# Second batch's causal steps: the middle chain's centring on ScalarE, VectorE pieces of two tiles, later weighings, three score banks to the last step

## Chip, cores and metric

The kernel runs on one core of one Trainium2 chip. The metric is the device time of one execution in microseconds (us); lower is better. The engines have their usual names: PE (TensorE), DVE (VectorE), ACT (ScalarE), POOL (GpSimd) and SP (SyncE, which issues most DMAs). They run side by side and meet at semaphores.

## What is computed

Two sequences (batches) of 1024 rows and 128 columns pass through four residual blocks: causal attention with 16 heads of 8, an int8 linear layer, a windowed attention with 16 heads of 64 that also sees 32 picked rows, and the same int8 linear layer again. Cut to what matters here:

```python
def _L0_attn_a_ref(x, W, b):                 # 16 heads of 8, causal over 1024
    qkv = jnp.einsum('btc,oc->bto', x, W) + b
    att = jnp.einsum('bhtd,bhsd->bhts', q, k) / math.sqrt(D)
    att = jax.nn.softmax(jnp.where(causal, att, -jnp.inf), axis=-1)
    return jnp.einsum('bhts,bhsd->bhtd', att, v)

def _xla_quantized_matmul(x2d, weight_q, weight_scale):      # "the linear layer"
    x_scale = jnp.maximum(jnp.max(jnp.abs(x2d), -1, keepdims=True), EPS) / 127.0
    x_q = jnp.clip(jnp.round(x2d / x_scale), -128, 127)
    return (x_q @ weight_q.T) * x_scale * weight_scale[None, :]

def _L0_attn_b_ref(x, ...):                  # 16 heads of 64, windows of 128
    h = x * jax.lax.rsqrt(jnp.mean(x * x, -1, keepdims=True) + EPS) * norm_w
    scores = h @ scorer_w + scorer_b
    _, idx = jax.lax.top_k(scores, 32)       # 32 rows that every window also sees
    ...

x = x + _L0_attn_a_ref(_layernorm(x), ...)
x = x + _L0_ffn_ref(_layernorm(x), ...)
x = x + _L0_attn_b_ref(_layernorm(x), ...)
x = x + _L0_ffn_ref(_layernorm(x), ...)
```

## The kernel before

The causal attention ("stage A") is worked in eight steps q = 0 to 7: batch q // 4, four heads each. In a step the following runs:

- **Maxima.** For each of 22 units k the PE forms scores of query rows (L1547) and adds the causal mask with one more matmul (L1550), in one of two turns of two PSUM banks (banks 0-1 and 2-3, `RING`). The DVE reduces a unit to row maxima (L944, `neg`), which frees the turn. The maxima of step q+1 are formed during step q. After the last unit the DVE splits the maxima into three bfloat16 parts (`split_maxima`), the PE transposes them (L1533, "rows"), the DVE copies them (L964, `nT`) and three DMAs put them under the queries (`load_rows`).
- **Scores and exponentials.** 38 units u: the PE forms transposed scores with the maximum taken off (L1570) in a bank of `SCORE_BANK`, the ACT takes the exponential (L1342, `probs`), and the POOL masks those units that touch the diagonal (L756). Three banks (4, 5, 6) take turns, but only two (4, 5) in step 7.
- **Weighings.** For 12 groups g the PE multiplies the probabilities with the values (L1591) into bank 7. It comes in pairs of groups. The ACT copies the sums (L1356), the PE turns them ("gather", L1606), the DVE divides (L978, L982) and the POOL adds to `xs` (L771).

Once step 3 is done, batch 0's attention is complete. Its linear layer, the norm of the next block, the scorer and the picking of 32 rows (items `("f", name, 0)`, "the middle chain" below) are slipped in between the instructions of steps 4 to 7, on all engines. Their names: `sa`/`sb` mean and variance of four tiles each, `rq` first guess of the root, `n1x`, `n2x` its steps on the POOL, `hi`/`lo` row extremes, `sz` the scale of quantisation, `zm` centring and scaling (`z`), `cl`/`rd` clip and round, `xt`/`xc` transpose, `mu` product, `ac` rescaling, `bi`/`ad` adding, `hn`/`xn` centring for the next block (`hn`, `xnb`), `hs` adding the latter, `ht`/`hc` transposing, `sc`/`sv` scorer, `t..` the top 32, `sp`, `hg`, `kg`, `vg` the picked rows' keys and values. From step 7 on, the projections q, k, v of the windowed attention ("stage B", 16 steps s, L1701 to L1783) begin, with scores `s0` to `s2`.

What stands where in each engine's row of instructions is set by planned times: every item gets a time from constants and tables, and each engine's list is sorted by it. Nothing is moved at run time; each engine works through its list and waits at semaphores.

```python
def f_time(offset):
    if offset >= TOP:
        return start_a(STEPS_A - 1) + 1.0 + offset - TOP
    return gather_time(GROUPS - 1) + 3.5 + 1.85 * offset
...
weighs = [done[UNITS_OF[g | 1][-1]] + SCORE_LAG + WEIGH_LAG for g in range(NG)]
...
SCORE_BANK = {(q, u): 4 + (q * NU + u) % (3 if q < STEPS_A - 1 else 2) for ...}
```

The planned length of a step is `STEP_A` = 30. A turn of the ring is taken again only when the unit two before it has been reduced, and score unit u waits for the exponential of the unit that had its bank before. `xt`, `mu`, `ht` and `sc` of batch 0 go through the maxima's ring too.

## Time and profile before

| | us |
|---|---|
| median of 3 runs | 646.08 |
| lowest and highest | 641.35, 646.37 |
| profiled execution, its own time | 650.13 |
| span of its trace | 648.4 |
| PE busy | 582.0 (90%) |
| DVE, ACT, POOL busy | 441.6, 396.4, 278.4 |

The trace is of one execution, which took 650.13 us; all times of its rows count from the first instruction. Between the trace's span and that execution's time lie 1.7 us. "Step q" below is the stretch from the start of the first exponential of step q to that of step q+1; step 7 ends with its last exponential. Line numbers are those of the kernel before; those of the changed kernel are higher by some.

### The profile page before, as it was taken

How to read it: one execution, taken by the hardware profiler on the slowest of the kernel's cores; microseconds unless marked ns; L12 is line 12 of the kernel's file. 1: busy time of each engine (PE TensorE's matmuls, PEld its weight loads, DVE VectorE, ACT ScalarE, POOL GpSimd, SP SyncE). 2: the span in 40 equal slices, each digit the busy share in tenths (PEclk: the TensorE clock that was granted, in tenths of full speed). 3: DMA queues.
4: the chain of work that ended last, by engine and by line, in shares of the span. 5: the costliest groups of instructions: out<-in, count | busy, mean ns of one | idle time of the engine just before them, and what ended most of it. 6: DMA issues, size and time to landing. Idle time of an engine off the chain costs nothing.

```text
span 648.4 us, 13279 instructions
## 1 busy us (share of the span) xinstructions
PE 582.0 (90%) x4824; PEld 361.2 (56%) x4824; DVE 441.6 (68%) x1248; ACT 396.4 (61%) x868; POOL 278.4 (43%) x508
## 2 busy tenths in 40 slices
PE   6787999999998898898999899799999999999974
PEld 3444444444342343333446777667777777777753
DVE  4877778777778678656537968359755757466564
ACT  3724666666665465456447777457766767767762
POOL 4776242313141733934012574955333244353451
PEclk9867999999998889968699999899999999999988
DMA  3330504173232220000000000000000000000000
GB/s 94 94 53 19 65 18 59 28 146 71 39 49 28 43 34 3 0 2 3 1 1 2 1 3 1 2 1 1 2 3 1 2 2 18 1 18 2 2 17 17
DMA packets 14565, 15.27 MB, mean 24 GB/s; under 512 B 2878, under 2 KB 10049, under 8 KB 14501
## 3 DMA queue, kind: packets, MB, share of 16 engines
q1 hardware_dynamic: 13951, 14.17, 12.0%
q8 instruction: 38, 0.62, 0.4%
q10 hardware_dynamic: 550, 0.26, 0.2%
q14 instruction: 26, 0.21, 0.1%
HBM read 3.67 MB, written 1.05 MB: 7 GB/s over the span
## 4 chain that ended last, share of the span: by engine, by line
PE 35%; ACT 12%; DVE 4%; POOL 3%; issue 3%; POOLq 0%; DVEq 0%; ACTq 0%
ACT pr L1411 5%; PE PS L1727 5%; PE PS L1742 4%; PE PS L1701 4%; PE PS L1783 4%; PE PS L1774 3%; PE PS L1591 3%; PE PS L1570 3%; PE PS L1765 2%; PE PS L1705 2%; ACT pT L1390 2%; ACT boT L1419 1%; DVE sums L1147 1%; POOL hn L808 1%; ACT pgT L1387 1%
## 5 line engine op out<-in xcount | busy, mean ns | idle before, releaser
L1342 ACT ACTIVATE probs<-PS 128x512 f32<-128x512 f32 (+1 forms) x304 | 158.0, 578 | 116.1 <-PE PS L1570 114.6
L944 DVE TENSOR_REDUCE neg<-PS 128x1 f32<-128x640 f32 (+7 forms) x176 | 172.6, 1025 | 56.3 <-PE PS L1550 55.9
L756 POOL TENSOR_SCALAR_AFFINE_SELECT probs<-probs 128x128 f32<-128x128 f32 (+2 forms) x176 | 61.0, 350 | 141.8 <-ACT probs L1342 137.6
L1547 PE MATMUL PS<-kst,qst 72*128 72x512 bf16 (+3 forms) x384 | 105.7, 354 | 14.0 <-DVE neg L944 6.4
L1570 PE MATMUL PS<-qst,kst 75*128 75x512 bf16 (+3 forms) x384 | 101.7, 344 | 4.6 <-ACT probs L1342 4.3
L1411 ACT ACTIVATE pr<-pr,nmin 128x160 f32<-128x160 f32 x256 | 86.8, 418 | 22.3 <-DVE nmin L1135 22.3
L1135 DVE CUSTOM_DVE_ANT_0 pr<-PS,masks 128x160 f32<-128x160 f32 x256 | 65.1, 319 | 35.2 <-PE PS L1727 34.9
L1591 PE MATMUL PS<-probs,va 128*16 128x512 f32 (+3 forms) x768 | 77.1, 519 | 4.3 <-POOL probs L756 4.3
L1547 PEld LDWEIGHTS PS<-kst,qst 72*128 72x128 bf16 x384 | 34.1, 103 | 65.7 <-DVE neg L944 28.5
L1147 DVE TENSOR_REDUCE sums<-pr 128x6 f32<-128x960 f32 (+1 forms) x48 | 49.9, 1039 | 28.4 <-ACT pr L1411 27.6
L869 POOL TENSOR_TENSOR prg<-pr,inv 128x192 f32<-128x192 f32 (+1 forms) x45 | 21.7, 482 | 92.7 <-DVE inv L1149 92.5
L870 POOL TENSOR_TENSOR pr<-pr,inv 128x768 f32<-128x768 f32 (+1 forms) x45 | 60.3, 1341 | 0.0
L1570 PEld LDWEIGHTS PS<-qst,kst 75*128 75x128 bf16 x384 | 32.1, 101 | 44.8 <-ACT probs L1342 21.8
L1550 PE MATMUL PS<-causal,identb 128*128 128x128 bf16 x256 | 56.2, 233 | 0.0
L1727 PE MATMUL PS<-kT,qT 64*128 64x160 f32 x512 | 44.3, 312 | 0.0
L1390 ACT ACTIVATE pT<-PS 128x512 f32<-128x512 f32 x64 | 36.1, 595 | 13.2 <-PE PS L1742 13.1
L1742 PE MATMUL PS<-ident,pr 128*128 128x128 f32 x256 | 39.0, 290 | 3.7 <-ACT pgT L1387 2.8
L1591 PEld LDWEIGHTS PS<-probs,va 128*16 128x16 f32 x768 | 17.7, 99 | 42.3 <-issue 22.7
L1727 PEld LDWEIGHTS PS<-kT,qT 64*128 64x128 f32 x512 | 36.2, 188 | 6.1 <-issue 5.2
L1774 PE MATMUL PS<-pT,vw 128*64 128x128 f32 x512 | 39.3, 288 | 0.3 <-ACT pT L1390 0.3
L1701 PE MATMUL PS<-wv,hT 128*128 128x512 f32 x64 | 32.1, 618 | 7.1 <-ACT kT L1400 7.1
L1705 PE MATMUL PS<-hT,wq 128*128 128x128 f32 x256 | 38.2, 295 | 0.0
(200 smaller groups left out, 882.0 us busy)
## 6 DMA issues: line engine op xcount, KB each, us to landing
qst<-parts SPq DMA_DIRECT2D x63, 64.0 KB
kst<-parts SPq DMA_DIRECT2D x63, 64.0 KB
out_dram<-xs SPq DMA_DIRECT2D x3, 256.0 KB, 2.2
...
```

The lines of the kernel that those rows point to most:

```text
L756: pool.affine_select(out=v, in_=v, compare_op=ALU.is_ge, fill=zero, base=0, pattern=[[0, nh], [1, P]], channel_multiplier=-1).then_inc(mas ...
L870: pool.tensor_tensor(pr[par][:, unit, 0:P], pr[par][:, unit, 0:P], over(inv[:, par, unit, None], [P, nh, P]), ALU.mult).then_inc(p_scaled, 1)
L944: dve.tensor_reduce(neg[:, q % 2, h0:h0 + nh, t], src, X, ALU.max, negate=True).then_inc(max_drained, 1)
L1135: ins = dve.tensor_tensor_reduce(pr[par][:, h0 + h], PS[:, slot + h % 2, KEYS * (h // 2):KEYS * (h // 2 + 1)], masks[at[0]][:, at[1]], 1.0 ...
L1342: act.activation(probs[:, at % PROB_SLOTS, 0:nh * wide], PS[:, SCORE_BANK[q, u], 0:nh * wide], ACT.Exp).then_inc(exped, 1)
L1411: ins = act.activation(pr[par][:, h], pr[par][:, h], ACT.Exp, bias=nmin[:, par, h:h + 1], scale=-1.0)
L1547: mm = pe.matmul(PS[:, bank, at:at + ws], qst[i][0:ROWS, h, P * t:P * (t + 1)], kst[i][0:ROWS, h, s0:s0 + ws], start=True, stop=not last_p ...
L1570: mm = pe.matmul(PS[:, bank, n * wide:(n + 1) * wide], kst[i][0:MROWS, h0 + n, P * j:P * (j + 1)], qst[i][0:MROWS, h0 + n, lo_:lo_ + wide] ...
L1591: mm = pe.matmul(PS[32 * h:32 * h + VCOLS, 7, lo_ - BANK * c:BANK], va[:, q // GROUPS, q % GROUPS, j, h], probs[:, s, (h % per) * wide:(h ...
L1727: mm = pe.matmul(PS[:, slot + half, KEYS * k:KEYS * (k + 1)], qT[rows, par, h0 // 2 + k], kT[rows, par, h0 // 2 + k], start=True, stop=True)
L1742: mm = pe.transpose(bank[:, P * r:P * (r + 1)], src, ident[:])
L1774: mm = pe.matmul(out_of(s, g, r), vw[:, s % 2, 4 * g + r], pT[:, 4 * g + r], start=False, stop=True, skip_group_check=True)
```

## The change

1. **Centring on ScalarE.** For batch 0, `zm` (8 tiles into `z`), `hn` (8 tiles) and `xn` (8 tiles into `xnb`) leave the POOL. The ACT makes them as `Identity(scale * x + bias)`, one tile each (`za`, `hb`, `xb`), with scale and bias read per partition. The bias, minus mean times scale, is a new small tile `shift`, which the DVE makes: one more instruction at the end of `sz`, and two in the new item `nb`. `za` waits for `sized`, `hb` and `xb` for `shifted`; `cl` becomes `cp` of two tiles and waits for `z_piece`.
2. **Pieces of two tiles on VectorE.** `sa1`, `sb1` (four tiles each) become `ma0` to `ma3` (two each), `sa2`, `sb2` become `mb0` to `mb3`, `cl0`, `cl1` become `cp0` to `cp3`. All of batch 0's items get new planned times, most of them later (tables `FIRST_F` and `PICKS_F` take the place of `f_time`).
3. **Weighings later.** `WEIGH_LAG` goes from 0.07 to 0.10 of a step, in all eight steps. A pair of weighings is placed one score unit later; weighings 8 and 9 of a step, which stood ahead of the next step's maxima unit 4 and score unit 0, come behind both. Copies, gathers and divisions move by about a unit too.
4. **Scores in three banks to the end.** Step 7 uses banks 4, 5, 6 like the others. The early items of batch 0 that used bank 6 (`sp`, `hg`, `kg`, `vg0`, `vg1`) share banks 0 to 3 with the first six projections, in turn. Stage B's first scores `s0` wait, as before, until banks 0 to 3 are all taken; that now includes `vg1`.
5. `PROLOGUE_B` goes from 15.5 to 14.0: the preparation of stage B's first step is placed 1.5 later within step 7.

```diff
-SCORE_LAG, WEIGH_LAG, TURN_LAG = 0.04, 0.07, 0.08
+SCORE_LAG, WEIGH_LAG, TURN_LAG = 0.04, 0.10, 0.08
-PROLOGUE_B = 15.5
+PROLOGUE_B = 14.0
...
+FIRST_F = {
+    "PE": [("xt", 37.0), ("mu0", 40.0), ("mu1", 43.0), ("ht0", 69.0), ("ht1", 71.5), ("sc0", 74.0), ("sc1", 76.0)],
...
+def f_items(engine):
+
+    items = [(gather_time(GROUPS - 1) + 3.5 + offset, "f", name, 0) for name, offset in FIRST_F[engine]]
+    items += [(start_a(STEPS_A - 1) + 1.0 + offset, "f", name, 0) for name, offset in PICKS_F[engine]]
...
-SCORE_BANK = {(q, u): 4 + (q * NU + u) % (3 if q < STEPS_A - 1 else 2) for q in range(STEPS_A) for u in range(NU)}
+SCORE_BANK = {(q, u): 4 + (q * NU + u) % 3 for q in range(STEPS_A) for u in range(NU)}
...
-    if _what == "f" and _at == 0:
-        place((_what, _name, _at), 6)
-    elif _what == "b" and _name in PROJECTIONS and _at == 0:
-        place((_what, _name, _at), PROJECTIONS.index(_name) % 4)
+    if _at == 0 and (_what == "f" or (_what == "b" and _name in PROJECTIONS)):
+
+        place((_what, _name, _at), _early % 4)
+        _early += 1
...
+                if name[:2] in ("ma", "mb"):
+                    k = int(name[2])
+                    if k == 0 and name[1] == "a":
+                        dve.wait_ge(added_y, GROUPS * (i + 1))
+                    if k == 0 and name[1] == "b":
+                        dve.wait_ge(f_added, 2 * (i + 1))
+                    chain(*[dve.bn_stats(raw[:, t], xs[:, i, t]) for t in (2 * k, 2 * k + 1)])
+                    chain(*[dve.bn_aggr(mv[:, i, t], raw[:, t]) for t in (2 * k, 2 * k + 1)])
+                elif name == "nb":
+                    dve.wait_ge(root_found, 2)
+                    for k in range(2):
+                        ins = dve.scalar_tensor_tensor(shift[:, 1 + k], mv[:, 0, :, 0], -1.0, roots[:, k], ALU.mult, ALU.mult)
+                    ins.then_inc(shifted, 1)
...
+                    if i == 0:
+                        chain(sizes(i, range(TILES)))
+                        dve.scalar_tensor_tensor(shift[:, 0], mv[:, 0, :, 0], -1.0, zi[:], ALU.mult, ALU.mult).then_inc(sized, 1)
...
+                if name[:2] in ("za", "hb", "xb"):
+                    t = int(name[2])
+                    which = ("za", "xb", "hb").index(name[:2])
+                    act.wait_ge(*((sized, 1) if which == 0 else (shifted, 1)))
+                    dst, by = ((z, zi), (xnb, roots[:, 0]), (hn, roots[:, 1]))[which]
+                    ins = act.activation(dst[:, t], xs[:, 0, t], ACT.Identity, bias=shift[:, which, t:t + 1], scale=by[:, t:t + 1])
...
-                    if i == 0:
-                        pe.wait_ge(exped, LAST_IN_BANK_6 + 1)
...
-                        pe.wait_ge(max_drained, COUNT["max", (STEPS_A - 1, NM)] + 1)
-                        pe.wait_ge(max_drained, COUNT["gather", (STEPS_A - 2, 0)] + 1)
...
+                if (what, name, at) == FIRST_EARLY:
+                    pe.wait_ge(max_drained, COUNT["gather", (STEPS_A - 2, 0)] + 1)
```

Three places show what moves. First the POOL at the end of step 4 (`L756` masks step 4's units 27 and on, `z` is the middle chain's). Before:

```order
L756 AFFINE_SELECT probs<-probs 128x128 x3
L800 TENSOR_SCALAR z<-xs,mv,zi 128x128 x2
L756 AFFINE_SELECT probs<-probs 128x128
L800 TENSOR_SCALAR z<-xs,mv,zi 128x128 x2
L756 AFFINE_SELECT probs<-probs 128x128 x3
L800 TENSOR_SCALAR z<-xs,mv,zi 128x128 x2
L756 AFFINE_SELECT probs<-probs 128x128
L756 AFFINE_SELECT probs<-probs 128x2x128
```

And in the changed kernel the same masks, behind the last step of the root:

```order
L395 TENSOR_TENSOR rstd<-root_y,root_a 128x8
L756 AFFINE_SELECT probs<-probs 128x128 x6
L756 AFFINE_SELECT probs<-probs 128x2x128 x2
L756 AFFINE_SELECT probs<-probs 128x512
L756 AFFINE_SELECT probs<-probs 128x128 x8
```

The eight centrings are gone from between the masks, and the last masks of the step stand in one run.

Second the ACT in step 6, from exponential 8 of the step on (`probs` are exponentials, `oT` is a copy of weighed sums, `hT` the scaled transpose `hc0`). Before:

```order
L1342 ACTIVATE probs<-PS 128x512 x7
L1356 ACTIVATE oT<-PS 128x512
L1342 ACTIVATE probs<-PS 128x512 x4
L1369 ACTIVATE hT<-PS,nw 128x512
L1342 ACTIVATE probs<-PS 128x512 x4
```

And in the changed kernel, from the same exponential on:

```order
L1366 ACTIVATE probs<-PS 128x512 x7
L1392 ACTIVATE hn<-xs,shift,roots 128x128
L1366 ACTIVATE probs<-PS 128x512
L1392 ACTIVATE hn<-xs,shift,roots 128x128
L1380 ACTIVATE oT<-PS 128x512
L1392 ACTIVATE hn<-xs,shift,roots 128x128
L1366 ACTIVATE probs<-PS 128x512
```

In this manner sixteen such pieces (`hn`, then `xnb`) now stand among exponentials 14 to 25 of step 6, the last two of them around `hc1`.

Third the DVE at the end of step 4 (`neg` are the maxima of step 5, then of step 6; `nT` copies the rows for the DMAs). Before:

```order
L956 TENSOR_TENSOR nparts<-nrest,nparts 128x32
L990 TENSOR_TENSOR size<-hi,mv 128x8
L990 TENSOR_TENSOR size<-mv,lo 128x8
L991 TENSOR_TENSOR size<-size 128x8
L992 TENSOR_TENSOR size<-size,rstd 128x8
L993 TENSOR_SCALAR scale<-size 128x8
L994 RECIPROCAL size<-scale 128x8
L995 TENSOR_TENSOR zi<-size,rstd 128x8
L964 COPY nT<-PS 96x128
L944 TENSOR_REDUCE neg<-PS 128x4 x2
L944 TENSOR_REDUCE neg<-PS 128x2 x3
```

And in the changed kernel:

```order
L959 TENSOR_TENSOR nparts<-nrest,nparts 128x32
L1061 TENSOR_REDUCE hi<-xs 128x4
L1061 TENSOR_REDUCE lo<-xs 128x4
L967 COPY nT<-PS 96x128
L947 TENSOR_REDUCE neg<-PS 128x4
L1061 TENSOR_REDUCE lo<-xs 128x4
L947 TENSOR_REDUCE neg<-PS 128x4
L993 TENSOR_TENSOR size<-hi,mv 128x8
...
L1067 SCALAR_TENSOR_TENSOR shift<-mv,zi 128x8
L947 TENSOR_REDUCE neg<-PS 128x2 x4
```

The scale (`sz`, eight instructions now) and one extreme have moved from ahead of the rows' copy to between the first maxima of step 6; two extremes stand ahead of the copy instead.

## Rows read from the trace of the kernel before

**Rows 1.** Steps 3 to 7: stretch, length, busy of PE, PEld, DVE, ACT, POOL; clock; DMA.

```profile
155.81:185.69 29.88, 29.11 (x235) 12.96 (x234) 23.14 (x30) 20.26 (x41) 8.21 (x23) 1.00 0.24 42
185.69:223.20 37.51, 32.56 (x234) 13.05 (x233) 29.11 (x59) 20.44 (x40) 16.54 (x43) 0.92 0.27 40
223.20:260.89 37.69, 34.07 (x251) 15.47 (x250) 29.82 (x61) 21.68 (x42) 14.95 (x38) 0.90 0.18 23
260.89:299.25 38.36, 35.11 (x218) 13.19 (x216) 24.62 (x32) 21.81 (x43) 24.59 (x49) 0.87 0.01 1
299.25:344.23 44.98, 40.45 (x257) 21.04 (x256) 24.28 (x65) 24.48 (x52) 8.62 (x23) 0.81 0.00 1
```

**Rows 2.** The same columns, for the four stretches of steps 4 to 7 at half clock.

```profile
203.40:206.80 3.40, 3.40 (x19) 0.64 (x17) 3.09 (x4) 0.26 (x1) 0.00 (x0) 0.50 0.00 0
220.50:230.70 10.20, 10.20 (x53) 4.88 (x46) 5.71 (x8) 4.02 (x8) 6.98 (x15) 0.50 0.53 68
275.10:285.30 10.20, 10.20 (x35) 4.15 (x37) 5.59 (x5) 5.62 (x10) 6.92 (x10) 0.50 0.01 2
302.40:319.50 17.10, 15.71 (x74) 7.76 (x74) 9.01 (x14) 8.41 (x17) 3.26 (x9) 0.50 0.00 1
```

**Rows 3.** Timeline, PE: start, us, instruction, idle time before it and who ended it.

```profile
198.78 0.55 PE L1547 MATMUL PS<-kst,qst 72*128 72x512 bf16 x2 [0.52 <-DVE neg L944]
...
203.24 0.48 PE L1547 MATMUL PS<-kst,qst 72*128 72x512 bf16 x1 [0.55 <-DVE neg L944]
...
220.21 0.65 PE L1591 MATMUL PS<-probs,va 128*16 128x384 f32 x4 [1.92 <-POOL probs L756]
...
255.27 0.28 PE L1547 MATMUL PS<-kst,qst 72*128 72x256 bf16 x1 [1.68 <-DVE nT L964]
...
269.52 0.52 PE L1591 MATMUL PS<-probs,va 128*16 128x384 f32 x4 [0.84 <-POOL probs L756]
...
274.64 0.41 PE L1591 MATMUL PS<-probs,va 128*16 128x128 f32 x8 [1.52 <-POOL probs L756]
...
303.01 0.50 PE L1570 MATMUL PS<-qst,kst 75*128 75x384 bf16 x1 [0.53 <-ACT probs L1342]
```

**Rows 4.** Timeline, POOL, step 4's end: a pair of centrings between masks.

```profile
218.34 1.57 POOL L800 TENSOR_SCALAR z<-xs,mv,zi 128x128 f32<-128x128 f32 x2
```

**Rows 5.** Timeline, DVE: maxima of step 3 and 4, the moments, rows' copy.

```profile
167.92 5.22 DVE L944 TENSOR_REDUCE neg<-PS 128x1 f32<-128x896 f32 x5 [0.46 <-PE PS L1550]
174.63 2.36 DVE L944 TENSOR_REDUCE neg<-PS 128x1 f32<-128x1024 f32 x2 [1.50 <-PE PS L1550]
...
185.41 1.23 DVE L944 TENSOR_REDUCE neg<-PS 128x2 f32<-128x1024 f32 x1 [1.49 <-PE PS L1550]
...
199.91 0.68 DVE L1045 TENSOR_REDUCE hi<-xs 128x4 f32<-128x512 f32 x1
...
212.82 0.16 DVE L990 TENSOR_TENSOR size<-hi,mv 128x8 f32<-128x8 f32 x1
...
214.01 0.22 DVE L964 COPY nT<-PS 96x128 bf16<-96x128 bf16 x1
...
252.36 0.86 DVE L1037 BATCH_NORM_STATS2 raw<-xs 128x6 f32<-128x128 f32 x4
253.26 0.38 DVE L1038 BATCH_NORM_AGGREGATE mv<-raw 128x2 f32<-128x6 f32 x4
```

**Rows 6.** Groups by shape, ACT: count, busy us, mean ns of one, idle before.

```profile
L1298 ACT ACTIVATE va<-PS 128x128 f32<-128x128 f32 x16 | 2.9, 297 | 0.0
...
L1371 ACT ACTIVATE hg<-PS,nw 128x128 f32<-128x128 f32 x2 | 0.7, 367 | 2.7 <-PE PS L1658 2.7
```

**Rows 7.** Timeline, ACT, step 3: exponentials and the idle time ahead of unit 22.

```profile
168.51 3.57 ACT L1342 ACTIVATE probs<-PS 128x512 f32<-128x512 f32 x7
173.98 2.72 ACT L1342 ACTIVATE probs<-PS 128x512 f32<-128x512 f32 x5 [1.91 <-PE PS L1570]
```

**Rows 8.** DMA issues: count, size of one, median us from issue to landing.

```profile
qst<-nT SPq DMA_DIRECT2D x24, 8.0 KB, 1.9
```

More of the change, by code:

```diff
@@ L144 @@
-F_POOL += [(f"xn{n}", 32.4 + 0.7 * n) for n in range(4)] + [(f"hs{n}", 35.6 + 0.8 * n) for n in range(4)]
-F_POOL += [("om", 47.0), ("kt0", 67.6), ("kt1", 77.0)]
-F_FIRST = {"xt": 18.5, "xc": 18.8, "mu0": 20.2, "ac00": 20.5, "ac01": 20.51, "mu1": 21.3, "ac10": 21.6, "ac11": 21.61,
-           "ad00": 21.1, "ad01": 21.8, "ad10": 22.5, "ad11": 23.4, "hc0": 36.3, "hc1": 37.8, "sv0": 39.8, "sv1": 41.8}
-AMONG_MAXIMA = ("xt", "mu0", "mu1", "ht0", "ht1", "sc0", "sc1")
+AMONG_MAXIMA = ("xt", "mu0", "mu1", "ht0", "ht1", "sc0", "sc1")
@@ L352 @@
 MISC_USES = list(_uses)
+FIRST_EARLY = min((n, bank, key) for key, (bank, n) in SPOT.items() if bank < 4 and n >= PROJECT_USES[bank])[2]
 FIRST_TURNED = min((n, key) for key, (bank, n) in SPOT.items() if bank == 4 and n >= PROJECT_USES[4])[1]
```

80 lines of the change are left out of this document (48 added, 32 removed).

## The prediction

> **What bounds the kernel now.** I read the page first, then stretches of whole steps, then the PE's timeline inside the long steps. The PE is busy for nine tenths of the span, but a busy share hides how fast it runs, so the steps come first. Step 3 takes 29.88 us with the PE busy for 29.11 at full clock, and steps 1 and 2 look the same: there the PE bounds, and nothing but less PE work would help. Steps 4, 5 and 6 take 37.51, 37.69 and 38.36 us and step 7 takes 44.98 [rows 1]. The middle chain adds little PE work to steps 4 to 6 (none in step 4), yet each is some 8 us longer. Two things fill the difference. The PE waits at named places: four times about 0.5 us, 2.06 in all, for the DVE's maxima in step 4; 1.92 us for a mask at step 4's end; 1.68 us for the rows' copy at step 5's end; 0.84 and 1.52 us for masks in step 6; and in step 7 for exponentials, nine waits of 4.4 us in all, of which 0.53 us at 303.01 is one [rows 3]. And after such waits the PE's clock is at its lower level, 1.2 GHz, for 3.4, 10.2, 10.2 and 17.1 us, together 40.9 us [rows 2]. Most matmuls take twice as long there, so up to 20 us of steps 4 to 7 are clock. Check on step 4: 29.9, plus 2.1 and 1.9 of waits, plus half of the 3.4 us and half of the 2.7 us of the second stretch that fall into it, is 37.0 against 37.51. Stage B, from about 353 us on, keeps its order, so it is taken as unchanged.
>
> **POOL's share.** The 24 centrings cost the POOL 0.79 us each, a pair 1.57 [rows 4], and stand between masks for which the PE waits. Without them the waits of 1.92, 0.84 and 1.52 us go: 4.3 us. What is late next there is the mask's own exponential, which is on time in step 3. The adds `ad10`, `ad11` now stand between masks 28 and 31 of step 5, but the weighing that needs those masks stands a unit later, so I cost them at nothing; without that cover they would cost some 0.7 us.
>
> **DVE's share.** A moments piece of four tiles took 252.36 to 253.64, about 1.3 us [rows 5]. One of two tiles has half the statistics but the same drain, about 0.78. In step 3 the DVE runs maxima 14 to 18 without a gap, 5.22 us for five, and gets 1.50 us of idle time ahead of unit 19 [rows 5]: DVE work put between 14 and 18 goes straight to the PE, work put behind 18 is absorbed. Before, 2.06 us got through there. Now `ma1` and `ma2` stand there, 1.56 us: gain 0.5. At step 4's end the scale of quantisation (212.82 to 214.01, 1.2 us, and one more instruction of 0.2) and one extreme (0.6 us, from an instruction of 0.68) come between the first maxima of step 6 [rows 5], about 2.0 us together. Maximum 4 needs the turn of maximum 2, and it now stands ahead of weighings 8 and 9, which gave the DVE 1.49 us of idle time ahead of it [rows 5]. So the cushion is gone just where the work was put: I charge 2.0 us of PE wait, bounds 0.5 (if the PE comes late anyway) and 3.0. At step 5's end two rescalings of 1.05 us stand ahead of the rows' copy where 2.6 us of moments stood: the wait of 1.68 goes, but `mb0` to `mb3`, four times 0.78 between maxima 1 and 6, cost about 1.2 through the same lost cushion, and `rd0`, `rd1` at 0.43 each among maxima 14 to 16 cost 0.9. Sum for the DVE: +0.5 − 2.0 + 1.7 − 1.2 − 0.9 = a loss of about 1.9 us.
>
> **ACT's share.** No row shows an ACTIVATE of 128x128 from SBUF with scale and bias both read per partition. Near ones, from PSUM: 297 ns with neither, 367 with one [rows 6]. A second operand at the price of the first makes 440; I allow up to 480, since the source is SBUF. Back to back, exponentials start every 0.5 us though one lasts 0.6 [rows 7], so a piece costs between 0.27 and 0.40 of ACT time; I take 0.35, nearer to the latter because it has the second operand. The eight `za` are 2.8 us over step 5's first nine exponentials, where the ACT of step 3 is idle for about that long in sum: I charge 0.4. The sixteen of step 6 are 5.6 us between exponentials 14 and 25. Step 3's ACT has 1.91 us of idle time in that place, ahead of unit 22 [rows 7], and the transposes `ht0`, `ht1` on the PE lengthen it by 1.8, of which `hc0`, `hc1` take 1.2 again. So 5.6 − 1.9 − 0.6 is about 3 us by which the ACT is late. Three banks of scores hide little of that. Charge 2.7, bounds 1.0 and 4.5.
>
> The Trainium skill weighs against this move: "ScalarE: Activation LUTs", sections "What ACT_TABLE_LOAD costs" and "Rules for kernel authors", prices each per-partition operand at about 93 ns above 186 + 0.833 per column, and sends adds and multiplies to VectorE. By it a piece is 0.48 us, or 0.39 behind another one (an estimate from that page), and the sum for step 6 would be 0.6 us dearer; the trace's 297 and 367 agree with it within 30 ns.
>
> **Three banks and step 7.** The waits for exponentials in the first part of step 7 (2.5 us in six waits, the one at 303.01 among them [rows 3]) go for the larger part: gain 2.0, bounds 0.5 and 3. Against this, score unit 0 of step 7 now stands ahead of weighings 8 and 9, and the three DMAs of the rows, issued 0.6 us apart, land 1.9 us after issue each [rows 8], so 3.2 us behind the rows' copy at best; the weighings (1.7 us) no longer cover that, so I charge 0.5. In steps 1 to 4 the same move leaves 0.1 to 0.6 us between the landing and the score unit, and I charge nothing; if it fails it costs 0.3 per step. `s0` now waits for `vg1` to be taken by the DVE, and the second step's projections come right behind `s2` and wait for the last exponential: together 1.0. `PROLOGUE_B` only moves the same items and is costed with them.
>
> **Sum of waits:** +4.3 − 1.9 − 0.4 − 2.7 + 2.0 − 0.5 − 1.0 = about 0. So the change doesn't remove idle time, it trades it: fewer waits of 1 to 2 us, more of 0.2 to 0.8. What it is worth is decided by the clock. The trace shows both sides. A run of four 0.5 us waits within 5 us was followed by half clock; so were 1.92 us, and 0.84 with 1.52, and three of 0.5 us in 3 us. The single 1.68 us of step 5 was not, nor the small waits in that step: its mean clock of 0.90 [rows 1] is explained by the 7.5 us of the second stretch alone. In the changed kernel the end of step 4 (about 2 us in 4 us) and the start of step 7 are likely to be followed by half clock, the ACT's stretch in step 6 may be, and steps 5 and 6 are mostly free of it. I take 16 us at half clock in place of 40.9, one stretch of about 10 and one or two short ones. That gives back 25 / 2 = 12.5 us.
>
> 650.1 − 12.5 is 637.6 for an execution like the profiled one. That one was 4 us above the median of 646.08, so the forecast for the median is **634 us**.
>
> **The rivals.**
> *All clean:* none of the new waits lowers the clock. Then 40.9 / 2 = 20.4 us come back: 650.1 − 20.4, less 4, is 625.6. For it: the waits are shorter. Against: step 7 has little PE work per exponential.
> *The clock doesn't care:* it falls about as often, at other places, since the PE still waits as long in sum. Then only 0 to 3 us are gained: 643 to 646. For it: step 7's 17.1 us at half clock followed three waits of only 0.5 us. The Trainium skill, "TensorE: Matmul & The Clock Gate", section "HAM oscillation — how this bites in real kernels", says this of banks that are cycled between groups of matmuls: short idle times alone make the clock fall again and again. The trace agrees at 302.4 us.
> *The ACT becomes the bound (slower):* with 0.40 us and more per piece, sixteen pieces and thirteen exponentials need 13 us and more, where the PE has 11. PE waits of 0.3 us per unit then follow each other over the whole stretch, the clock stays low from step 6 into step 7, and with the losses at their upper bounds (3.0 + 4.5 in place of 2.0 + 2.7) and some 55 us at half clock, it is 650.1 + 2.8 + 7, less 4, about 656. It decides from about 0.45 us per piece on.
> *Not what it says:* the pieces wait for `shift` because the root comes late on the POOL; `nb` then blocks the DVE's maxima for 1 us. It would cost 1 to 2 us and is within the forecast's range.
>
> **How the numbers follow.** Forecast (628 to 640) 0.53; all clean 0.15; the clock doesn't care 0.25; ACT bound 0.07. About 1% is what a measurement of this kernel can tell from no change, that is 639.6 and 652.5. Faster: 0.53 × 0.95 + 0.15 + a tenth of 0.25 = 0.68; slower 0.05; same the remaining 0.27. The range from 624 to 646 leaves out the ACT case and the ends of the others, 0.15 to 0.2.
>
> **What the profile after would show.** Right: no PE wait for L756's masks in steps 4 to 6; step lengths of about 34, 34 and 35 us and step 7 below 39; half clock for 10 to 20 us before stage B. A piece on the ACT of 0.44 to 0.48 us; a PE wait of 1 to 2 us at step 4's end ahead of maximum 4 or beside it. Steps 1 to 3 at 29.9 ± 0.3. Stage B the same length. Wrong: if step 6 is longest, the ACT price was the failing term; if half clock is still about 40 us, the clock was; if stage B's first steps take longer, I missed the cost of the moved preparation.

## The result, and the profile after

The changed kernel takes **641.58 us** (median of 20 runs, 638.33 to 644.01) against 646.33 for the kernel before (20 runs, 640.93 to 650.35): ratio 0.9921, interval 0.9898 to 0.9944. That is 0.8% faster, where 1.9% was forecast. Its profiled execution took 640.23 us (span 638.5, mean clock 0.961) against 650.13 (648.4, 0.936), so the profiled pair differs by 9.9 us and the medians by 4.8. That gap is part of the answer below. In three of the experiments a few executions took over 1.5% longer than the fastest of the same kernel; the medians leave these out, and the counts say how many executions are left.

Steps 3 to 7 of the kernel after, in the columns of [rows 1]:

```profile
155.08:185.53 30.45, 29.43 (x237) 12.95 (x233) 23.18 (x30) 20.62 (x41) 8.22 (x24) 1.00 0.25 41
185.53:219.39 33.86, 30.13 (x237) 12.91 (x233) 29.67 (x60) 21.28 (x41) 10.84 (x36) 1.00 0.26 40
219.39:255.41 36.02, 32.33 (x253) 14.25 (x249) 28.06 (x49) 24.20 (x48) 13.75 (x31) 0.95 0.23 31
255.41:293.36 37.95, 32.67 (x221) 11.96 (x217) 25.63 (x46) 27.42 (x59) 13.24 (x39) 0.94 0.01 2
293.36:335.11 41.75, 36.91 (x257) 19.85 (x249) 23.82 (x58) 22.80 (x49) 7.98 (x23) 0.89 0.01 1
```

Steps 4 to 7 are 149.58 us long, before 158.53. The PE's idle time in them (length less busy time) is 17.5 us, before 16.3: as forecast, it hardly changed. The PE's busy time fell by 10.2 us, and the reason is the last column but two. At half clock (again four stretches, as in [rows 2], but short ones) are now 17.0 us instead of 40.9. If matmuls take twice as long there, half of the difference, 12.0 us, is given back (an estimate). The busy time fell by less, since a step now has 0.3 us more of it from another cause (29.11 and 29.43 in step 3). The four stretches:

```profile
237.30:240.70 3.40, 3.40 (x18) 1.37 (x20) 1.88 (x2) 2.11 (x3) 0.00 (x0) 0.50 0.00 0
274.80:278.20 3.40, 3.40 (x16) 0.60 (x18) 1.22 (x1) 3.25 (x8) 0.00 (x0) 0.50 0.00 0
291.90:298.70 6.80, 6.05 (x32) 1.37 (x36) 5.50 (x8) 2.17 (x4) 1.57 (x6) 0.50 0.01 1
312.40:315.80 3.40, 3.40 (x16) 2.90 (x14) 2.53 (x6) 1.35 (x3) 0.00 (x0) 0.50 0.00 0
```

But steps 1 to 3, which the change was not costed to touch, went from 29.88 to 30.45 us each. The PE's timeline, against [rows 3], shows the new waits: one small one that comes in every step (178.43), and those of the long steps.

```profile
178.43 0.39 PE L1605 MATMUL PS<-qst,kst 75*128 75x512 bf16 x1 [0.32 <-ACT probs L1366]
...
218.35 0.39 PE L1582 MATMUL PS<-kst,qst 72*128 72x512 bf16 x1 [1.70 <-DVE neg L947]
...
272.14 0.39 PE L1605 MATMUL PS<-qst,kst 75*128 75x512 bf16 x1 [0.68 <-ACT probs L1366]
...
274.26 0.39 PE L1605 MATMUL PS<-qst,kst 75*128 75x512 bf16 x1 [0.86 <-ACT probs L1366]
...
292.65 0.61 PE L1605 MATMUL PS<-qst,kst 75*128 75x512 bf16 x1 [1.89 <-DMA qst<-nT]
...
310.98 0.40 PE L1686 MATMUL PS<-indexf,ones 1*128 1x32 f32 x2 [1.87 <-DVE indexf L1110]
```

No wait for a mask is left (4.3 us in [rows 3]). In their place stand 1.70 us for a maximum behind the quantisation's scale, 1.54 us for exponentials behind ACT's pieces, 1.89 us for the rows' transfer (issue to landing 1.9 us, as in [rows 8]) and 1.87 us for the index of the first picks. ACT's pieces, by shape, as [rows 6]:

```profile
L1392 ACT ACTIVATE z<-xs,shift,zi 128x128 f32<-128x128 f32 x8 | 4.0, 499 | 0.1
L1392 ACT ACTIVATE xnb<-xs,shift,roots 128x128 f32<-128x128 f32 x8 | 3.9, 502 | 0.0
L1392 ACT ACTIVATE hn<-xs,shift,roots 128x128 f32<-128x128 f32 x8 | 3.9, 496 | 0.0
```

### The profile page after: what moved, and what is told of

The parts are those of the page before. It is cut to its first block, busy times and chain, and to the rows that moved or that the text cites. A ratio compares the mean times of both kernels' runs of the same rounds, so it can differ in the third digit from the quotient of the medians.

```text
span 638.5 us, 13291 instructions
## 1 busy us (share of the span) xinstructions
PE 570.0 (89%) x4824; PEld 354.4 (56%) x4824; DVE 443.3 (69%) x1253; ACT 405.4 (63%) x892; POOL 259.9 (41%) x484
## 4 chain that ended last, share of the span: by engine, by line
PE 55%; DVE 19%; ACT 15%; issue 5%; POOL 4%; DMA 1%; SPq 0%; POOLq 0%; DVEq 0%; ACTq 0%
PE PS L1626 10%; DVE neg L947 8%; PE PS L1582 7%; PE PS L1605 6%; ACT pr L1446 5%; PE PS L1758 5%; PE PS L1773 4%; PE PS L1732 4%; PE PS L1814 4%; PE PS L1805 3%; PE PS L1796 2%; ACT pT L1425 2%; PE PS L1736 2%; PE PS L1585 1%; ACT boT L1454 1%
## 5 line engine op out<-in xcount | busy, mean ns | idle before, releaser
L756 POOL TENSOR_SCALAR_AFFINE_SELECT probs<-probs 128x128 f32<-128x128 f32 (+2 forms) x176 | 60.1, 344 | 147.8 <-ACT probs L1366 143.7
L1582 PE MATMUL PS<-kst,qst 72*128 72x512 bf16 (+3 forms) x384 | 101.6, 342 | 14.3 <-DVE neg L947 8.7
L1626 PE MATMUL PS<-probs,va 128*16 128x512 f32 (+3 forms) x768 | 74.8, 509 | 0.0
L1582 PEld LDWEIGHTS PS<-kst,qst 72*128 72x128 bf16 x384 | 31.7, 100 | 56.5 <-DVE neg L947 30.3
L1585 PE MATMUL PS<-causal,identb 128*128 128x128 bf16 x256 | 54.4, 227 | 0.0
L1736 PE MATMUL PS<-hT,wq 128*128 128x128 f32 x256 | 36.9, 287 | 0.3 <-ACT probs L1366 0.3
```

The costliest lines, as they stand in the source:

```text
L756: pool.affine_select(out=v, in_=v, compare_op=ALU.is_ge, fill=zero, base=0, pattern=[[0, nh], [1, P]], channel_multiplier=-1).then_inc(mas ...
L1582: mm = pe.matmul(PS[:, bank, at:at + ws], qst[i][0:ROWS, h, P * t:P * (t + 1)], kst[i][0:ROWS, h, s0:s0 + ws], start=True, stop=not last_p ...
L1585: mm = pe.matmul(PS[:, bank, at + ws - P:at + ws], identb[:], causal[:], start=False, stop=True)
L1626: mm = pe.matmul(PS[32 * h:32 * h + VCOLS, 7, lo_ - BANK * c:BANK], va[:, q // GROUPS, q % GROUPS, j, h], probs[:, s, (h % per) * wide:(h ...
```

## The experiments

Each ratio is to the kernel before, run beside the experiment on the same chip. The experiments ran on four chips, and before's median was between 647.4 and 649.0 there. "Theory A", "B" and "C" are those of the expectation above each result. "Base" below is the changed kernel with weighings at 0.07.

**1. The weighings alone.** Edit on the changed kernel:

```
-SCORE_LAG, WEIGH_LAG, TURN_LAG = 0.04, 0.10, 0.08
+SCORE_LAG, WEIGH_LAG, TURN_LAG = 0.04, 0.07, 0.08
```

> The changed kernel, with the weighings back at their old lag (0.07 in place of 0.10), all else as changed. In the trace after, steps 1 to 3 are 30.45 us long, before they were 29.88; score unit 30 waits 0.32 us for an exponential in each step. Theory A, the later weighings cost 0.5 to 0.6 us in each of seven steps, a term that the prediction set to nothing: steps 1 to 3 return to 29.9, and the time is 3 to 4 us below the changed kernel's 641.6, so about 638, unless masks come late again. Theory B, the longer step has another cause (three tables, placement of other work): steps 1 to 3 stay at 30.4 and the time stays within 1 us of 641.6. Theory C, the later weighings are what hides the masks and exponentials of steps 4 to 7: waits for masks (line 756) come back, with half clock behind them, and the time is 645 or more.

636.68 us (6 runs), ratio 0.9832 (0.9801 to 0.9863). Steps 1 to 3 are 29.9 again, step 7 is 35.5. Theory A holds, and the gain of 4.9 us is larger than its 3 to 4. The timeline of the PE shows how: the weighings, 1.91 us, again stand between a score unit and the next, and are the cover for the exponential that frees the bank; at 178.18 there is no wait, where after has the 0.32.

```profile
175.82 0.59 PE L1605 MATMUL PS<-qst,kst 75*128 75x512 bf16 x2
176.34 1.91 PE L1626 MATMUL PS<-probs,va 128*16 128x512 f32 x16
178.18 0.55 PE L1605 MATMUL PS<-qst,kst 75*128 75x512 bf16 x2
```

The wait for the rows' transfer is gone too, since weighings 8 and 9 cover it again, and with it step 7's half clock. Step 4 pays: it is 35.71 us instead of 33.86, with waits of 0.47 and 0.91 us at the rows' copy and 6.8 us at half clock behind them. Steps 4 and 7 of this kernel:

```profile
184.87:220.58 35.71, 32.59 (x235) 13.90 (x234) 29.97 (x60) 21.33 (x43) 10.45 (x35) 0.90 0.27 40
...
295.71:331.24 35.53, 31.70 (x245) 17.44 (x247) 23.39 (x58) 22.87 (x49) 7.93 (x23) 1.00 0.01 2
```

**2. The same number on the kernel before:**

```
-SCORE_LAG, WEIGH_LAG, TURN_LAG = 0.04, 0.07, 0.08
+SCORE_LAG, WEIGH_LAG, TURN_LAG = 0.04, 0.10, 0.08
```

> The kernel before, with one number changed: weighings at lag 0.10 in place of 0.07. Theory A (later weighings cost 0.57 us per step by themselves): steps 1 to 3 become about 30.45, and the time is about 3 us above that of before, so 649, less what the later weighing saves in waits for masks in steps 4 to 6 (up to 4.3 us of waits and some half clock), so 644 to 650. Theory B: steps 1 to 3 stay at 29.9. Theory C (the later weighings are what ends the waits for masks, not the relieved POOL): the waits of 1.92, 0.84 and 1.52 us for masks are gone here too, and the time is 642 or less.

644.0 us (10 runs), ratio 0.9957 (0.9926 to 0.9988): here the later weighings gain. Steps 1 to 3 are 30.44 (Theory A's 0.57 us each), but the waits for masks fall from 4.3 us in three to 1.7 in two. So the number has a price per step everywhere and part of its return where masks are late. The rest of the return is not there: step 5 is 42.0 us long (before 37.7), while step 7 is 4.7 us shorter than before. In it the PE is idle for longer, 6.4 us instead of 4.5, but only 1.4 us are at half clock instead of 17.1. Why the clock held there stays open.

```profile
295.83:336.12 40.29, 33.91 (x257) 17.89 (x249) 25.83 (x67) 24.49 (x52) 9.25 (x24) 0.98 0.00 1
```

**3. Two banks in step 7 of the changed kernel.**

```
-SCORE_BANK = {(q, u): 4 + (q * NU + u) % 3 for q in range(STEPS_A) for u in range(NU)}
+SCORE_BANK = {(q, u): 4 + (q * NU + u) % (3 if q < STEPS_A - 1 else 2) for q in range(STEPS_A) for u in range(NU)}
```

> The changed kernel, with two banks of scores in step 7 as before, in place of three. The prediction gave three banks 2.0 us of waits (0.5 to 3), and step 7's half clock fell from 17.1 to 6.8 us or so, worth 5 us more. Theory A, the third bank carries the shorter step 7 (41.75 against 44.98): step 7 is 44 to 45 us long again and the time is 643.5 to 646. Theory B, step 7 is shorter for other reasons (fewer waits before it): step 7 stays at 42 to 43 and the time within 1 us of 641.6.

645.2 us (8 of 12 runs), ratio 0.9951 (0.9913 to 0.9989): Theory A. Step 7 is 44.45 us at a mean clock of 0.81, as [rows 1] has it, against 41.75 at 0.89; its idle time is no longer than with three banks.

```profile
293.52:337.97 44.45, 40.17 (x255) 19.80 (x249) 24.21 (x59) 23.61 (x49) 8.08 (x23) 0.81 0.00 1
```

**4. The centring on ACT alone, on the kernel before**, at the old places of POOL's pieces; the functions as in the change's diff:

```
+ON_ACT = [(f"za{n}", 8.8 + 0.4 * n) for n in range(TILES)] + [(f"hb{n}", 30.6 + 0.35 * n) for n in range(TILES)]
+ON_ACT += [(f"xb{n}", 33.4 + 0.35 * n) for n in range(TILES)]
...
+    extra = ON_ACT if table is F_ACT else [("nb", 30.2)] if table is F_DVE else []
+    first = [x for x in table if x[0][:2] not in ("zm", "hn", "xn")] + extra
```

> The kernel before, with one part of the change alone: the centring of the middle chain for the second batch goes from POOL to ACT as 24 pieces of 128x128 and one shift on DVE, everything else (four-tile moments, places, lag 0.07, banks) as before. Theory A, the relief of POOL is what ends the mask waits and most of the half clock in steps 4 to 6: no PE waits of 1.9, 0.84 and 1.5 us for masks, steps 4 and 6 are 1.5 to 3.5 us shorter each, step 7 stays at about 45, and the time is 641 to 643. Theory B, the ACT pieces take back what POOL gives (exponentials late in step 6): step 6 is 38 or longer and the time is within 1 us of before. Prices: a piece 0.49 us, 0.38 from start to start.

645.2 us (12 runs, 637.8 to 647.1), ratio 0.9933 (0.9895 to 0.9971). All three waits for masks are gone, and 2.3 us for exponentials in five waits have come. Step 6 is 33.2 us long, step 4 however 39.0, with 13.6 us at half clock. By the waits this is Theory A. The time lies between the two theories: 2.1 us below before's median of 647.4 on that chip, or 4 by the ratio, whose interval leaves 2 to 7.

**5. Eight of ACT's pieces back on POOL** (base):

```
-    + [(f"xb{n}", 68.0 + 0.6 * n) for n in range(TILES)] + [("hc0", 69.6), ("hc1", 72.1)],
+    + [("hc0", 69.6), ("hc1", 72.1)],
...
+    + [(f"xn{n}", 63.5 + 1.5 * n) for n in range(4)]
```

> The first experiment's kernel (changed, weighings at 0.07, 636.68 us) with eight of ACT's 24 pieces, the xb ones of step 6, taken back to POOL as four pairs of 1.57 us. In step 6 of that kernel the PE waits 1.5 us in four pieces for exponentials behind ACT's pieces (score units 18 to 21), where the prediction charged ACT 2.7. Theory A, ACT's pieces are what makes step 6 the longest (38.7): without eight of them these waits fall to 0.7 or less, step 6 is 1 to 2 us shorter, time 634.5 to 636. Theory B, the waits come from the hb pieces, which stay, or masks become late on POOL again: step 6 within 0.5 us or longer, time 636.5 to 639.

640.44 us (6 runs), ratio 0.9885 (0.9822 to 0.9948). The waits at score units 18 to 21 are 1.3 us, against 1.5: Theory B by the waits, since the `hb` pieces stand just ahead of them. Step 6, 37.65 us, lies within the base's own two (37.5 and 38.7). The total, above what either theory gave, doesn't judge the edit: step 5, in which no instruction differs from the base, was 40.4 us instead of 36.4, with 13.6 us at half clock instead of 3.4, of it 6.8 from 245.7 on.

**6. The whole centring back on POOL** (base; two-tile moments, banks and places as changed, but for the clipping pieces `cp`, which stand 0.5 to 3.5 us later and wait for all of `z`, and for `nb`, which is gone):

```
-    + [(f"cp{n}", 24.0 + 2.5 * n) for n in range(4)] + [("rd0", 33.0), ("rd1", 34.5), ("ac00", 40.6), ("ac01", 40.61), ("ac10", 43.6), ("ac11", 43.61)]
-    + [(f"mb{n}", 48.5 + 2.0 * n) for n in range(4)] + [("rq2", 56.0), ("nb", 61.5), ("sv0", 74.6), ("sv1", 76.6)],
-    "ACT": [(f"za{n}", 21.0 + n) for n in range(TILES)] + [("xc", 37.5)] + [(f"hb{n}", 62.5 + 0.6 * n) for n in range(TILES)]
-    + [(f"xb{n}", 68.0 + 0.6 * n) for n in range(TILES)] + [("hc0", 69.6), ("hc1", 72.1)],
-    "POOL": [("n11", 12.0), ("n12", 13.5), ("n13", 15.0)] + [(f"bi{n}", 29.5 + 2.0 * n) for n in range(4)]
+    + [(f"cp{n}", 27.5 + 1.5 * n) for n in range(4)] + [("rd0", 33.0), ("rd1", 34.5), ("ac00", 40.6), ("ac01", 40.61), ("ac10", 43.6), ("ac11", 43.61)]
+    + [(f"mb{n}", 48.5 + 2.0 * n) for n in range(4)] + [("rq2", 56.0), ("sv0", 74.6), ("sv1", 76.6)],
+    "ACT": [("xc", 37.5)] + [("hc0", 69.6), ("hc1", 72.1)],
+    "POOL": [("n11", 12.0), ("n12", 13.5), ("n13", 15.0)] + [(f"zm{n}", 20.5 + 1.5 * n) for n in range(4)] + [(f"bi{n}", 29.5 + 2.0 * n) for n in range(4)]
...
+    + [(f"hn{n}", 61.5 + 1.3 * n) for n in range(4)] + [(f"xn{n}", 67.0 + 1.3 * n) for n in range(4)]
```

> The first experiment's kernel (weighings at 0.07) with the centring back on POOL: all 24 pieces as twelve pairs of 1.57 us, the tables of places and the two-tile moments otherwise as changed, three banks in step 7. So it is the change without its first part. Theory A, POOL's relief is what carries the gain: waits of PE for masks of 1 to 2 us come back in steps 4 to 6 and half clock behind them, time 643 to 647. Theory B, the gain is from the third bank and from the finer pieces on DVE: time within 2 us of 636.7. For the prediction: POOL's term was 4.3 us of waits.

633.48 us (6 runs), ratio 0.9791 (0.9727 to 0.9854): faster, against both theories. No wait for a mask came back. Step 6 is 33.38 us at full clock, against 38.73 and 37.54 in the base's two profiles; 1.8 us of the 5.3 to the first of them are less idle time of the PE, the rest is mostly clock. It was run again with the kernels of 13 to 15:

> The best kernel so far that differs from the changed one in two parts only (weighings at 0.07, centring on POOL), again, on the chip of the other three: 633.5 within 1.5 us. Its waits should repeat to 0.05 us; where half clock falls may not.

634.9 us (5 runs), ratio 0.9815 (0.9792 to 0.9838), and the same waits. Its steps 4 to 7, in the columns of [rows 1]:

```profile
183.07:218.79 35.72, 32.60 (x235) 13.94 (x234) 29.81 (x60) 20.57 (x41) 13.50 (x39) 0.90 0.26 39
218.79:256.95 38.16, 34.06 (x251) 14.37 (x250) 29.53 (x52) 21.70 (x42) 16.57 (x35) 0.91 0.20 26
256.95:290.33 33.38, 30.45 (x219) 11.72 (x217) 25.14 (x43) 21.19 (x42) 25.66 (x55) 1.00 0.01 2
290.33:325.83 35.50, 31.70 (x245) 17.44 (x247) 23.07 (x56) 22.86 (x49) 7.93 (x23) 1.00 0.00 1
```

POOL is busy for 25.66 us of 33.38 in step 6 and the PE waits for none of it. Its timeline at the end of step 4 shows the centring pairs of 1.57 us still between masks, as in [rows 4]; now the long masks come ahead of a pair, and POOL waits for exponentials (1.13 us) rather than the PE for masks:

```profile
217.69 0.63 POOL L756 TENSOR_SCALAR_AFFINE_SELECT probs<-probs 128x512 f32<-128x512 f32 x1
219.45 0.29 POOL L756 TENSOR_SCALAR_AFFINE_SELECT probs<-probs 128x128 f32<-128x128 f32 x1 [1.13 <-ACT probs L1363]
219.74 1.57 POOL L800 TENSOR_SCALAR z<-xs,mv,zi 128x128 f32<-128x128 f32 x2
221.26 0.54 POOL L756 TENSOR_SCALAR_AFFINE_SELECT probs<-probs 128x128 f32<-128x128 f32 x2
```

**7. Extremes, scale and first centring later by 3 to 4.5 us of planned time, index matmul by 1.4 us** (base; `sp` from 15.8 to 17.2, `za` from 25.0, `bi` from 33.5, and):

```
-    ("hi1", 14.0), ("lo0", 15.5), ("lo1", 17.0), ("sz", 19.0)]
-    + [(f"cp{n}", 24.0 + 2.5 * n)
+    ("hi1", 18.5), ("lo0", 20.0), ("lo1", 21.5), ("sz", 23.0)]
+    + [(f"cp{n}", 27.0 + 2.0 * n)
```

> The first experiment's kernel (636.68 us) with three of the four extremes, the quantisation's scale and the first centring placed some 4 to 6 us later on DVE, ACT and POOL, behind the first maxima of the next step, and the index matmul of step 7 placed 1.4 us later on the PE. The waits there in that kernel: 0.47 and 0.91 us at the end of step 4 behind extremes, 1.53 us in step 7 for the index. Theory A, these are DVE's terms of the prediction and go where the work has cover: step 4 is 1 to 3 us shorter (half clock of 6.8 us follows them), step 7 about 0.7 shorter, time 632.5 to 635. Theory B, the DVE is the bound all through step 5, so that work moved later only moves the wait: step 4 shorter and step 5 longer by the same, time 635.5 to 638.

636.73 us (6 runs), ratio 0.9836 (0.9775 to 0.9897): Theory B. Step 4 falls to 32.03, step 5 rises to 39.05 with waits of 0.89, 0.94 and 0.59 us. Only step 7 keeps its gain (33.7).

**8. A planted delay** in the undisturbed step 2 (base). Unit 15's maximum is computed three times:

```
+                for _ in range(2 if (q, k) == (3, 15) else 0):
+                    chain(dve.tensor_reduce(neg[:, q % 2, h0:h0 + nh, t], src, X, ALU.max, negate=True))
```

> The first experiment's kernel (636.68 us) with one planted delay in the undisturbed step 2: the DVE reduces maximum unit 15 of step 3 three times in place of once, 2.0 us more of DVE work among maxima 14 to 18, where the rows before give no slack. It prices a wait by itself. Theory A (the prediction's pricing of waits and clock apart): PE waits 2.0 us, and half clock follows for 3.4 to 10.2 us, so step 2 is 31.9 plus 1.7 to 5 us, 33.6 to 37. Theory B, one lone wait in a full step costs just its length: step 2 is 31.5 to 32, no half clock, time 638.5. Theory C, the idle time ahead of unit 19 takes half of it: step 2 below 31.3.

642.9 us (11 of 12 runs), ratio 0.9932 (0.9887 to 0.9977), some 4 to 6 us above the base. DVE and PE at the place, then step 2 and its stretch at half clock:

```profile
136.74 2.20 DVE L948 TENSOR_REDUCE neg<-PS 128x1 f32<-128x896 f32 x2
```

```profile
140.12 0.93 PE L1584 MATMUL PS<-kst,qst 72*128 72x512 bf16 x2 [2.20 <-DVE neg L949]
```

```profile
123.64:158.75 35.11, 32.14 (x235) 13.47 (x234) 25.48 (x32) 20.34 (x40) 8.25 (x23) 0.90 0.48 95
139.90:146.70 6.80, 6.58 (x25) 1.61 (x26) 3.48 (x4) 1.08 (x2) 0.00 (x0) 0.50 0.78 251
```

One wait of 2.20 us made the step 5.24 us longer: 2.20 plus half of 6.8, less 0.4. The next step is 29.85 again. Theory A for the step. The 1.68 us of [rows 3] had no half clock behind them, so one such wait can be followed by it and need not be. The edit is in step 2 alone, but step 5 of this execution has 13.6 us at half clock too (40.4 us), so the total does not price the wait.

**9. The change without its first part** (6 with weighings at 0.10, the edit of 2; one DVE instruction of the scale's chain, 0.2 us, stays), and beside it the changed kernel and the base again.

> The change without its first part: exactly the changed kernel (weighings at 0.10, three banks, two-tile pieces), with the 24 centrings on POOL. With weighings at 0.07 the same step back gave 633.48 against 636.68. Theory A, ACT's pieces cost some 3 us by themselves (two waits for exponentials in step 6, then half clock) and POOL's relief brings nothing, since the masks are on time in the new places: 637 to 639.5 against the changed kernel's 641.6, step 6 shorter than 37.95 by 3 or more. Theory B, POOL's relief matters just where the weighings are late or early in another way: mask waits, 642 or more.

639.2 us (10 of 12 runs), ratio 0.9860 (0.9823 to 0.9897). Step 6 is 34.3 us instead of 36.5 and 38.0; the only waits over 1 us are the 1.7 for the maximum, 2.4 for the rows' transfer and 1.9 for the index. Theory A.

> The changed kernel itself, unchanged, on the chip of the other three, so that they can be compared with it: 641.6 within 1 us, same steps (30.45 each for 1 to 3). Its second profile also shows how far step lengths repeat: if clock falls are fixed by the waits, the stretches at half clock come at the same places and lengths; if not, the waits stay and the stretches differ.

641.8 us (12 runs), ratio 0.9931 (0.9898 to 0.9964).

> The changed kernel with weighings at 0.07 again, on the chip of the other three. If the later weighings cost 3 to 5 us: 636.7 within 1 us and 4 to 5 below the changed kernel of this call. If the first result was the chip's: within 2 us of it. Its step 5 was 36.4 us without the half clock at 246 us, and 40.4 with it in two kernels that are the same up to there.

639.07 us (6 runs), ratio 0.9883 (0.9829 to 0.9937): 2.7 us below the changed kernel here, short of the 4 to 5 expected, and 4.9 the first time; over both, 12 runs of the base have a median of 637.0 and 32 of the changed kernel 641.7.

**10. Smaller moves on 6** (`zm` from 22.5, `sp` 17.2, and):

```
-("hi1", 14.0), ("lo0", 15.5), ("lo1", 17.0), ("sz", 19.0)]
+("hi1", 17.9), ("lo0", 18.5), ("lo1", 20.0), ("sz", 21.5)]
```

> The centring on POOL and weighings at 0.07 (633.48 us), with three extremes, the scale and the first centring some 2.5 us later, behind the rows' copy and the first maximum, and the index matmul 1.4 us later on the PE. Theory A, the waits of 0.47 and 0.91 us at the end of step 4, half clock of 6.8 us behind them, and 1.50 us in step 7 go, and the pieces are early enough not to crowd step 5: step 4 at 32 to 33.5 against 35.71, step 5 within 0.5 of 38.2, step 7 at 34, time 629 to 631.5. Theory B, as where they were moved by 4 to 6 us, step 5 takes it back: 632.5 to 634.5.

632.45 us (6 runs), ratio 0.9789 (0.9738 to 0.9839). Step 4 is 32.6, but step 5 is 42.1 with 13.7 us at half clock, behind a mask (0.97 us) and a maximum (1.41 us): Theory B for step 5, and no gain that the runs resolve.

**13. The banks alone, on the kernel before** (the first tiles of chain and projections in banks 0 to 3 and the waits for them as in the change's diff):

```
-PROLOGUE_B = 15.5
+PROLOGUE_B = 14.0
...
-SCORE_BANK = {(q, u): 4 + (q * NU + u) % (3 if q < STEPS_A - 1 else 2) for q in range(STEPS_A) for u in range(NU)}
+SCORE_BANK = {(q, u): 4 + (q * NU + u) % 3 for q in range(STEPS_A) for u in range(NU)}
```

> The kernel before with the part on the banks alone: three banks of scores in step 7 too, the middle chain's and the projections' first tiles in banks 0 to 3, and the prologue 1.5 us earlier. Taking the third bank out of the changed kernel cost 5 us (646.7 against 641.6). Theory A, it gives the same here: step 7 is 41.5 to 43 instead of 44.98, the kernel 641 to 644 against 647 to 648 of before. Theory B, it only pays where the places are new: step 7 above 44, 646 or more. Theory C, it is all of the gain that the places are credited with: below 640, step 7 near 36.

643.0 us (6 runs), ratio 0.9933 (0.9914 to 0.9951). The time is Theory A's; step 7 is shorter than its 41.5 to 43 and near Theory C's 36. (The expectation has the prologue's move the wrong way round: 14.0 places it later.) The three waits for masks are 1.93, 0.85 and 1.52 us here, as before. Step 7, against the last of [rows 1]:

```profile
297.66:334.76 37.10, 33.30 (x245) 18.75 (x247) 22.34 (x56) 22.87 (x49) 7.94 (x23) 0.95 0.00 1
```

**14. The places alone** (6 with two banks in step 7; the edit is that of 3).

> Centring on POOL, weighings at 0.07, new places and two-tile pieces, but two banks of scores in step 7: what the new places give without the banks. Theory A, places and banks add up: with 633.5 for both and some 5 us for the third bank, 637 to 640; steps 4 to 6 as with three banks (35.7, 38.2, 33.4), step 7 about 39. Theory B, the banks carry all of it: 643 or more. Theory C, the places carry it: within 1.5 us of the kernel with three banks of this call.

639.81 us (6 runs), ratio 0.9899 (0.9873 to 0.9925). Banks and places multiply to 0.9833; with both it is 0.9815. Theory A.

**15. The index matmul alone, later** (on 6):

```
-    "PE": [("sp", 15.8), ("hg", 18.0), ("kg", 20.5), ("vg0", 21.5), ("vg1", 23.2)],
+    "PE": [("sp", 17.2), ("hg", 18.0), ("kg", 20.5), ("vg0", 21.5), ("vg1", 23.2)],
```

> Centring on POOL and weighings at 0.07 (633.48 us), with the index matmul 1.4 us later in the PE's order and nothing else. Theory A, the wait of 1.50 us goes and no other comes: step 7 is 33.7 instead of 35.5, time 631 to 632.5. Theory B, the picks' chain is bound by DVE, so what follows the index comes later by the same: stage B's prologue takes it back, time within 0.5 us of 633.5.

633.04 us (5 runs), ratio 0.9777 (0.9757 to 0.9797), beside 634.9 without the edit, a difference that the runs don't resolve. The wait for the index is gone, and step 7 is 33.74 instead of 35.50:

```profile
293.13:326.87 33.74, 31.44 (x245) 17.58 (x247) 23.10 (x56) 22.87 (x49) 7.93 (x23) 1.00 0.00 1
```

But in this execution 3.4 us at half clock stand right behind the step, and from the last exponential on it takes 305.3 us instead of 303.6. That is all of the gain given back, as Theory B has it for the time, though by the clock and not by the picks' chain:

```profile
326.70:330.10 3.40, 3.40 (x23) 1.80 (x16) 2.21 (x7) 2.06 (x7) 1.85 (x3) 0.50 0.03 7
```

With 10 it is the fastest version found, 2.2% faster than before: the change less its centring on ACT and less its later weighings.

## Why the prediction was wrong, point by point

**From the profiled execution to the median: the step that failed most.** "That one was 4 us above the median of 646.08, so the forecast for the median is 634 us." For an execution like the profiled one the sum gave 637.6, and the profiled one of after took 640.23: a miss of 2.6. The median of after, however, is 1.35 above its profiled execution and not 3.6 below (637.6 to 634), which is another 5.0 of the miss of 7.6. The 4 us were mostly half clock. In 27 executions of the kernel before, the time goes with the mean clock: three at 0.951 took 641.1 to 641.7 us, nine at 0.943 644.1 to 646.8, three at 0.938 647.3 to 647.4, nine at 0.936 (that of the profiled one) 648.2 to 649.8, three at 0.931 650.3 to 650.4. The clock's term, read from an execution with a low clock, already held most of these 4 us, and I took them off a second time.

No trace of the kernel before at another clock exists, so where they lie is an estimate: what comes ahead of step 0 and behind step 7 together takes 368.8 to 375.3 us in the 18 profiles, 371.5 in the middle and 372.1 in that of before, so this part was ordinary there. An execution at the median then has some 155 us in steps 4 to 7 instead of 158.5, and the change, at 149.6 and 149.7 in its two profiles, gained 5 to 6 us there and not 9. Seen the other way, the changed kernel gained nothing but clock: its executions at the same mean clock of 0.951 took 643.8 to 644.3 us (three), 2.7 more than before's, and 21 of its 32 executions are at 0.956 or 0.959.

The 2.6 come from these parts of the profiled pair: steps 4 to 7 are 9.0 us shorter, steps 1 to 3 together 1.7 longer, and the opening, step 0 and the rest 2.6 shorter (of it 1.1 only because the first exponential of step 1 now comes ahead of two weighings), together the 9.9 against 12.5.

The experiments, which compare medians, name the same miss by its parts. The later weighings, for which the sum had 0.5, cost 3 to 5 us. The centring on ACT, for which it had a net gain of 1.2 (4.3 less 0.4 and 2.7), cost 2 to 3. Against the forecast that makes 6 to 9 us, so about the whole miss of 7.6, and with both taken back the kernel takes 633.5 and 634.9 us, about the 634 forecast for the whole. That it comes so close is luck, as the parts below missed in both directions.

**The clock: right in its sum for the profiled pair, not in its places.** 16 us at half clock were forecast, 17.0 measured, and 12.5 us of gain against 12.0 (by half of the difference). Forecast were about 10 us in one stretch, likeliest at step 4's end; measured are 3.4, 3.4, 6.8 and 3.4, and none behind the 1.70 us wait at step 4's end (3.4 in the second profile, at 218.9). So the close sum is partly luck. That a wait is followed by half clock was read from before's rows; the planted delay shows it by itself. The rival that the clock doesn't care is out for the sum, but see the last section for its places. What the prediction names for it from "TensorE: Matmul & The Clock Gate" of the Trainium skill stands there in the section "A second HAM failure mode: psum-queue depth-cycling".

**The later weighings, costed at nothing ("if it fails it costs 0.3 per step"): missed.** They cost 0.57 us in each undisturbed step, 1.7 in steps 1 to 3 (forecast 29.9 ± 0.3, measured 30.45), and the 1.89 us just ahead of step 7, charged 0.5. Taking them back is worth 3 to 5 us. I looked at how long the DMA had to land and not at what the weighings covered besides: the exponential that frees a score bank. Of the 0.57 us the trace shows 0.25 as more idle time (1.02 and 0.77); the other 0.32 is longer busy time of the PE, whose cause stays open.

**POOL's relief, +4.3: the waits went, but the relief was not needed for it.** The change without it has no mask waits either. Relief (4), later weighings (2) and new places with the two-tile pieces (14) each end most or all of the same 4.3 us. Costed one by one they each look like the gain, and only the first that is applied pays. The relief that is not needed leaves its price.

**ACT's pieces, −0.4 and −2.7: right in kind.** A piece takes 0.50 us and the next can start 0.38 to 0.39 later; I had 0.35 for that, and 0.44 to 0.48 for a single piece. The waits behind them were 1.54 us, below the 2.7, but half clock followed (274.8), which the sum of waits didn't hold. What the part costs net of POOL's relief is 2.6 us by the medians of 9 (641.8 and 639.2), and 2.1 by those with weighings at 0.07 (637.0 and 634.9, over all their runs). The pieces, the DVE's `nb` and the earlier `cp` are in this price together. Sixteen pieces at 0.385 take 0.6 us more than at 0.35. By "ScalarE: Activation LUTs" of the Trainium skill, section "What ACT_TABLE_LOAD costs", a piece is 0.48 us alone and 0.39 behind another (an estimate from its prices), and the trace agrees, with 0.50 and 0.38 to 0.39; what it advises instead, adds and multiplies on VectorE (section "Rules for kernel authors"), no run here tried; 9 has them on the POOL.

**DVE's terms: mixed.** The maximum behind `sz` waited 1.70 us (2.0 forecast), the rows' copy's 1.68 went as forecast. The losses at `mb` and `rd` were costed at 2.1, and the profile has that: 0.82 and 0.45 us for the maxima among the `mb`, 0.21 and 0.59 behind `rd0` and `rd1`. Two more waits for maxima in step 5, 0.88 and 0.52 us (244.29 and 246.77), were in no term; the kernel before has 0.30, 0.40 and 0.41 in that stretch. At `ma` the four waits of 2.06 us became one of 0.65: a gain of 1.4 where 0.5 was forecast.

**Three banks, +2.0 of waits: right as waits, but worth 3.5 to 5 us.** Alone on the kernel before (13) they take the waits for exponentials of step 7 from 4.1 to 2.0 us (the prediction's nine waits of 4.4 us count in one of 0.35 behind another copy of the ACT). The index's wait, 1.50 us there and 1.87 in the changed kernel, is what the faster step runs into, and it was not in the sum; so the idle time falls from 4.5 only to 3.8. Most of the worth is clock: the half clock falls from 17.1 to 3.4 us, and step 7 is 7.9 us shorter in the profile, where the medians differ by 4.8. By medians the third bank is worth 3.6 in the changed kernel (3) and 4.9 in 14 against 16.

**The forecasts of step lengths did not agree with the sum.** 34, 34, 35 and "below 39" add up to at most 142 us, 16.5 less than before, while the sum said 12.5. Step 4 came at 33.9; steps 5 to 7 at 36.0, 38.0 and 41.8. Adding the four numbers would have shown that one of the two was wrong.

**Stage B** from the last exponential on is 303.4 us, before 304.2: unchanged, as forecast.
